# Layer 0 attention in thirds: q and k projected once with exchanged halves, scores as plain fp32 products of two 64-row halves

### What is the reference?

```python
q = (x @ Wq.T)...; k = (x @ Wk.T)...; v = (x @ Wv.T)...      # 16, 4, 4 heads of 64
rot = jnp.concatenate([-x2, x1], axis=-1)                    # halves of a head exchanged
q, k = x * cos + rot * sin                                   # for q and for k
scores = jnp.einsum('bhtd,bhsd->bhts', qi, ki) * mask        # mask: exp(-slope * (t - s)), t >= s
o = jnp.einsum('bhts,bhsd->bhtd', scores, vi) + ...
out = out.reshape(b, s, NH * HD) @ Wo.T
h = gelu(einsum(x, alpha * sign(w1)) + b1, approximate=False)
out = einsum(h, alpha * sign(w2)) + b2
```

### What does the change do?

- Each sequence is handled in three parts ("thirds") instead of eight steps; the FFN's first product and q, k of the next sequence are done one sequence ahead.
- q (four groups of two pairs) and k (once, two units) are projected, copied plain to SBUF by ScalarE, and the 32-row halves of each head are exchanged by four SBUF-to-SBUF transfers; GpSimd multiplies the exchanged copy by sin, VectorE the PSUM result by cos, and VectorE adds them. High and low parts of q and k are gone.
- Scores are plain fp32 products on 64 rows: one side on rows 0 to 63, the other on rows 64 to 127, each of 512 columns, written to two PSUM banks; six such sets per sequence. Masks and value products are 512 columns wide on each side.
- The FFN's first weights are their signs, exact in fp32r, so two products are left of three, and alpha is applied as ScalarE's scale. Norms' last steps move from VectorE to ScalarE, small sums to GpSimd.
- Tables shrink: decay from 128 x 8 x 768 to 128 x 2 x 2 x 4 x 256 values, k's weights by half.

Of the engine programs' bodies (after `def body`) mostly the new lines are shown; their old lines are in the kernel above.

```diff
+            def turn(to, plain, signal):
+
+                for at in range(0, P, HD // 2):
+                    other = at ^ (HD // 2)
+                    sp.dma_start(to[at:at + HD // 2], plain[other:other + HD // 2]).then_inc(signal, 16)
+
+            def turn_q(h, b):
+                wait_apart(sp, (s_zero, 1), (qe_ready, 4 * b + h + 1), (q_ready, 4 * b + h - 1))
+                turn(qr[h % 2], qsb[h % 2], q_turned[h])
+
             def body(b, par, cur, prev, nxt):
-                if nxt:
-
-                    sp.wait_ge(kf_ready, b + 2)
-                    for to, start in ((HD, HD // 2), (HD + HD // 2, 0)):
-                        sp.dma_start(kf[to:to + HD // 2], kf[start:start + HD // 2]).then_inc(kd_ready[1 - par], 16)
+                if cur:
+                    turn_q(3, b)
+                if nxt:
+                    wait_apart(sp, (s_zero, 1), (ke_ready, b + 2), (k_ready, b + 1))
+                    turn(kr, ksb, k_turned)
+                    for h in (0, 1, 2):
+                        turn_q(h, b + 1)
                 if not prev:
...
+            def sines(h, b):
+                pool.wait_ge(q_turned[h], 64 * b + 64)
+                g.tensor_tensor(qr[h % 2][:], qr[h % 2][:], over2(rope_s), ALU.mult).then_inc(qs_ready, 1)
...
+                if cur:
+                    sines(3, b)
+                if nxt:
+                    pool.wait_ge(k_turned, 64 * b + 128)
+                    g.tensor_tensor(kr[:], kr[:], over2(rope_s), ALU.mult).then_inc(ks_ready, 1)
+                    sines(0, b + 1)
+                    sines(1, b + 1)
+                if prev:
+                    wait_apart(pool, (s_c, 1), (agg2, b), (xn2_ready, b - 1))
+                    norm(1, b - 1, pl2, rs2)
+                    rms(b - 1)
+                if prev:
+                    rows = x1[:, bass.ds(2 * b - 2, 2), :]
+                    wait_apart(pool, (s_c, 1), (xn2_ready, b))
+                    g.tensor_tensor(rows, rows, xn2[:], ALU.add).then_inc(xres_ready, 1)
+                if nxt:
+                    sines(2, b + 1)
...
+            def scores(s, b, par):
+
+                unit, part = s // 3, s % 3
+                keys = slice(0, P) if part != 1 else slice(P, S)
+                pairs = slice(4 * unit, 4 * unit + 4) if part == 1 else slice(4 * unit + part, 4 * unit + part + 2)
+                at = slice(P, S) if part == 1 else slice(0, S)
+                reach(pe, mask_ready, 6 * b + s - 1)
+                for side in range(2):
+                    r = slice(side * HD, (side + 1) * HD)
+                    last = t.matmul(bank_s[s % 2][:, side, :], kk[par][r, unit, keys], qf[r, pairs, at], start=True, stop=True)
+                last.then_inc(s_done, 1)
+
+            def values(m, b, par):
+
+                unit, half = m // 2, m % 2
+                pe.wait_ge(mask_ready, 6 * b + (3 * unit + 2 if half == 0 else 3 * unit + 3))
+                reach(pe, ot_ready, 4 * b + m)
+                first, second = pp[3 * unit + 2 * half], pp[3 * unit + 1]
+                own = bank_av[:].rearrange("p (i t) -> p i t", i=2)
+                for side in range(2):
+                    g = 2 * unit + side
+                    t.matmul(bank_av[side * HD:(side + 1) * HD, :], vv[par][:, 0, g * HD:(g + 1) * HD], first[:, side, :],
+                             start=True, stop=False, skip_group_check=True)
+                for side in range(2):
+                    g = 2 * unit + side
+                    last = t.matmul(own[side * HD:(side + 1) * HD, :, P:S], vv[par][:, 1, g * HD:(g + 1) * HD],
+                                    second[:, side, 2 * half * P:2 * (half + 1) * P], start=False, stop=True, skip_group_check=True)
+                last.then_inc(av_done, 1)
+
+            def project_q(h, bank):
+                for i in range(2):
+                    j = 2 * h + i
+                    last = product(bank[:, i * S:(i + 1) * S], wqh[:, j, :], wql[:, j, :], xnTh[:], xnTl[:])
+                last.then_inc(q_done, 1)
+
...
+            def ffn_in(half, bank):
+                for i in range(2):
+                    rows = slice((2 * half + i) * P, (2 * half + i + 1) * P)
+                    t.matmul(bank[:, i * S:(i + 1) * S], sign1[:, rows], xnTh[:], start=True, stop=False)
+                    last = t.matmul(bank[:, i * S:(i + 1) * S], sign1[:, rows], xnTl[:], start=False, stop=True)
+                last.then_inc(f_done, 1)
...
+                if cur:
+                    pe.wait_ge(k_ready, b + 1)
+                    pe.wait_ge(q_ready, 4 * b + 1)
+                    scores(0, b, par)
+                    pe.wait_ge(q_ready, 4 * b + 2)
+                    scores(1, b, par)
+                if prev:
+                    values(2, b - 1, nb)
+                if cur:
+                    pe.wait_ge(gh_ready, 2 * b + 2)
+                    project_q(3, G0)
+                    pe.wait_ge(qc_ready, 4 * b + 3)
+                    reach(pe, lg_ready, b - 1)
+                    for c in range(TPS):
+                        q = slice(c * P, (c + 1) * P)
+                        last = product(G1[:, c * S:(c + 1) * S], xnTh[:, q], xnTl[:, q], wvh[:], wvl[:])
+                    last.then_inc(v_done, 1)
+                if prev:
+                    pe.wait_ge(ot_ready, 4 * b - 2)
+                    mix_heads(0)
+                if nxt:
+                    pe.wait_ge(xn_ready, b + 2)
                     if cur:
+                        pe.wait_ge(qc_ready, 4 * b + 4)
+                    for c in range(TPS):
+                        last = t.transpose(G0[:, c * P:(c + 1) * P], xn[:, c, :], ident[:])
+                    last.then_inc(t_done, 1)
+                if prev:
+                    values(3, b - 1, nb)
+
+                if cur:
+                    pe.wait_ge(q_ready, 4 * b + 3)
+                    scores(2, b, par)
+                    scores(3, b, par)
+                    pe.wait_ge(v_ready, b + 1)
+                    values(0, b, par)
+                if nxt:
+                    pe.wait_ge(xnT_ready, b + 2)
+                    for u in range(UNITS):
+                        last = product(G1[:, u * S:(u + 1) * S], wkh[:, u, :], wkl[:, u, :], xnTh[:], xnTl[:])
+                    last.then_inc(k_done, 1)
+                    project_q(0, G0)
+                    pe.wait_ge(kc_ready, b + 2)
+                    project_q(1, G1)
+                if prev:
+                    pe.wait_ge(ot_ready, 4 * b)
+                    mix_heads(1).then_inc(o_done, 1)
+
+                if cur:
+                    pe.wait_ge(q_ready, 4 * b + 4)
+                    scores(4, b, par)
+                    scores(5, b, par)
+                    values(1, b, par)
+                if nxt:
+                    pe.wait_ge(qc_ready, 4 * b + 5)
+                    ffn_in(0, G0)
+                    pe.wait_ge(qc_ready, 4 * b + 6)
+                    project_q(2, G1)
+                if cur:
+                    pe.wait_ge(gh_ready, 2 * b + 2)
+                    reach(pe, x1a, b)
+                    ffn_out(0, par)
+                if nxt:
+                    pe.wait_ge(gh_ready, 2 * b + 3)
+                    ffn_in(1, G0)
+                if prev:
+                    pe.wait_ge(xn2_ready, b)
+                    if nxt:
+                        pe.wait_ge(qc_ready, 4 * b + 7)
+                    elif cur:
+                        pe.wait_ge(v_ready, b + 1)
+                    else:
+                        pe.wait_ge(lg_ready, b - 1)
+                    for c in range(TPS):
+                        t.transpose(G1[:, c * P:(c + 1) * P], xn2[:, c, :], ident[:])
+                        back = S + (TPS - 1 - c) * P
+                        last = t.transpose(G1[:, back:back + P], xn2[:, c, :], flip[:])
+                    last.then_inc(t2_done, 1)
+                if cur:
+                    ffn_out(1, par)
+                if prev:
+                    pe.wait_ge(x2T_ready, b)
+                    for c in range(TPS):
+                        last = t.matmul(G1[:, c * E:(c + 1) * E], x2T[nb][:, c * P:(c + 1) * P], gate[:], start=True, stop=True)
+                    last.then_inc(lg_done, 1)
...
+            def plain(h, b, bank):
+                act.wait_ge(q_done, 4 * b + h + 1)
+                if isinstance(b, int) and 4 * b + h < 2:
+                    pass
+                else:
+                    act.wait_ge(q_turned[(h - 2) % 4], 64 * b + (64 if h >= 2 else 0))
+                a.activation(qsb[h % 2][:], bank[:].rearrange("p (i t) -> p i t", i=2), ACT.Copy).then_inc(qe_ready, 1)
+
+            def gelu(half, b, par, bank):
+                act.wait_ge(f_done, 2 * b + half + 1)
+                for i in range(2):
+                    k = 2 * half + i
+                    last = a.activation(gh[par][:, k, :], bank[:, i * S:(i + 1) * S], ACT.Gelu, bias=b1[:, k:k + 1], scale=alpha[:, k:k + 1])
+                last.then_inc(gh_ready, 1)
...
+            def mask(s, b):
```

(147 more changed lines are left out.)

382 lines of the change are left out of this document (87 added, 295 removed).

### What did one profiled run look like?

One profiled execution on the slowest core, in us unless ns is written; L12 is line 12 of the kernel. 1 busy time (PEld: TensorE's weight loads), 2 busy tenths in 40 slices (PEclk: granted clock), 3 DMA queues, 4 the chain that ended last, 5 costly groups with the idle time before them and its releaser, 6 DMA issues. The chain is left out here.

```text
span 1916.3 us, 41695 instructions
## 1 busy us (share of the span) xinstructions
PE 1717.6 (90%) x11940; PEld 1373.0 (72%) x11941; DVE 1091.5 (57%) x2338; ACT 1071.1 (56%) x2533; POOL 901.6 (47%) x1074
## 2 busy tenths in 40 slices
PE   1999999999999999999996589969999999899866
PEld 1778787787878787778875356648999999744446
DVE  5687878778787878787784820003333333333354
ACT  1887877778787878777784111114444444322273
POOL 0565655465555556455553277768500000066635
PEclk9999999999999999999998699979999999989989
DMA  6010101011010101010112422211111111199904
GB/s 213 8 40 21 39 19 38 25 33 30 27 33 25 38 19 38 19 38 25 33 30 64 146 88 92 93 58 49 51 47 48 47 47 48 48 309 317 280 22 121
DMA packets 157929, 132.41 MB, mean 69 GB/s; under 512 B 16243, under 2 KB 146677, under 8 KB 157653
## 3 DMA queue, kind: packets, MB, share of 16 engines
q1 hardware_dynamic: 147364, 109.27, 19.4%
q0 software_dynamic: 8320, 17.19, 2.9%
q10 hardware_dynamic: 2208, 5.51, 0.9%
HBM read 80.13 MB, written 43.38 MB: 64 GB/s over the span
## 5 line engine op out<-in xcount | busy, mean ns | idle before, releaser
L418 POOL TENSOR_TENSOR q_stack_low<-q_stack,q_stack_high 128x512 fp32r<-128x512 f32 x256 | 341.7, 1335 | 429.7 <-ACT q_stack_high L555 417.4
L548 ACT ACTIVATE q_twice<-bank_q 64x256 f32<-64x256 f32 x1024 | 387.1, 378 | 136.2 <-PE bank_q L432 127.2
L618 DVE TENSOR_TENSOR probs<-bank_s,decay 128x512 f32<-128x512 f32 (+1 forms) x512 | 280.9, 549 | 62.4 <-PE bank_s L432 55.2
L1120 DVE TENSOR_TENSOR slot_rowsT_low<-bank_rowsT,slot_rowsT_high 128x128 fp32r<-128x128 f32 x136 | 39.6, 291 | 398.7 <-ACT slot_rowsT_high L1103 398.7
L627 DVE TENSOR_TENSOR q_stack<-q_twice,rope_q 128x512 f32<-128x512 f32 x256 | 236.1, 922 | 0.9 <-ACT q_twice L548 0.9
L472 PE MATMUL bank_av<-probs,v_rows 128*64 128x256 f32 (+1 forms) x2048 | 223.0, 339 | 0.0
L430 PE MATMUL bank_s<-q_stack_high,k_twice_high 128*128 128x512 f32 (+1 forms) x512 | 192.8, 376 | 17.0 <-DVE probs L618 12.9
L1099 ACT ACTIVATE silu_a<-bank_a 128x448 f32<-128x448 f32 x136 | 74.0, 544 | 220.6 <-PE bank_g L1064 220.6
L832 PE MATMUL bank_x<-wtap,x2T_back 128*128 128x256 f32 x512 | 135.8, 411 | 51.4 <-DMA x2T_back<-scratch_x2T 35.7
L555 ACT ACTIVATE q_stack_high<-q_stack 128x512 fp32r<-128x512 f32 x256 | 161.8, 632 | 35.5 <-DVE q_stack L627 30.2
L472 PEld LDWEIGHTS bank_av<-probs,v_rows 128*64 128x64 f32 x2048 | 124.2, 136 | 72.1
(11 more groups left out here) (257 smaller groups left out, 3888.5 us busy)
## 6 DMA issues: line engine op xcount, KB each, us to landing
toeplitz<-scratch_kpad SPq DMA_DIRECT2D x32, 1024.0 KB
slot_rows<-scratch_slot_in SPq DMA_DIRECT2D x136, 64.0 KB, 1.8
scratch_slot_out<-slot_result SPq DMA_DIRECT2D x136, 64.0 KB, 1.6
k_twice<-k_twice SPq DMA_DIRECT2D x64, 128.0 KB, 2.3
scratch_x2T<-x2T SPq DMA_DIRECT2D x32, 256.0 KB, 2.1
scratch_slot_in<-zero_rows SPq DMA_DIRECT2D x32, 256.0 KB, 2.3
x<-in_x SPq DMA_DIRECT2D x8, 512.0 KB, 7.1
scratch_h_rows<-h_rows SPq DMA_DIRECT2D x32, 128.0 KB, 1.9
```

Of the source, the lines that this page charges most:

```text
L418: g.tensor_tensor(ql[nq][:], qs[j % 2][:], qh[nq][:].bitcast(F32), ALU.subtract).then_inc(ql_ready, 1)
L548: last = a.activation(qd[(j + 1) % 2][half * HD:(half + 1) * HD, h, :], bank_q[h * HD:(h + 1) * HD, 0:S], ACT.Copy)
L618: v.tensor_tensor(pp[j % 2][:, columns], bank_s[c][:, 0:2 * (S - c * P)], decay[:, j, columns], ALU.mult).then_inc(mask_ready, 1)
```

### What were the times without the change?

| | |
|---|---|
| median of 3 runs | 1919.17 us (1916.98 to 1921.43) |
| the profiled execution | span 1916.3 us |
| TensorE busy in the span | 1717.6 us (90%) |
| VectorE, ScalarE, GpSimd busy | 1091.5, 1071.1, 901.6 us |
| layer 0's weights in, first split | 30.47 us from the start |
| layer 0, 120 to 600 us: TensorE, VectorE, ScalarE, GpSimd busy | 467.7, 378.1, 374.4, 267.5 us; granted clock 1.00 |
| after layer 0, 1150 to 1300 us: TensorE busy | 126.2 us; granted clock 0.90 |

### Faster or slower?

Run time went up by 4.7%.

| | before | after |
|---|---|---|
| median of 4 runs | 1918.08 us (1916.76 to 1921.43) | 2007.17 us (2005.63 to 2008.51) |
| ratio, 95% interval | | 1.0466 (1.0451 to 1.0481) |
| profiled execution, span | 1916.3 us | 2004.1 us |
| one sequence of layer 0 | 30.92 us | 34.05 us |

The kernel is 89 us slower. The last row is the mean distance between two copies of x2T in the trace, of which each sequence has one: from the first to the 30th, divided by 29 (106.4 to 1003.0 us, and 105.3 to 1092.7). The last two distances are left out, since no next sequence is worked on in them and they are shorter. The last copy starts at 1130.1 us for 1041.8, which is 88.3 us later, so the whole loss lies in the loop of layer 0.

A forecast was written before the change was run, and what follows sets the result against it. TensorE bounds layer 0: about 24 us of work plus 4 of waits make about 28 us a sequence, 3 less; times 32 is 96, plus 5 at the start, giving 1818 us, range 1755 to 1895.

The forecast's parts named there:

- The two row halves of the array work at once: Layer 0 scores on TensorE: if row halves run together, a set costs about 0.95 us and scores 5.7, 2.7 less.
- the forecast's 0.47 for one instruction: TensorE scores: a 512-column fp32 instruction takes about 0.47 us, and each product needs two.
- TensorE's work falls by some 4.5 us: TensorE per layer 0 sequence: scores, k projected once, sign weights and wider value products cut 28.4 us to about 24.
- 0.5 forecast: TensorE's value products in layer 0: making them wider saves about 0.5 us a sequence.
- A wait stands in the third part: VectorE waits for k's transfers, delaying residual, second norm, GELU and second FFN product; all waits put at 4 us.
- over 1 us: Exchange of halves in layer 0: issuing four transfers adds over 1 us; the key transfer lands in 2.3 us.
- The clock stays full: TensorE in layer 0: taken at full clock over 120 to 600 us; no term for a slower clock.
- Strongest other way: TensorE scores: row halves run one after the other, scores 11 us, time about 1960 us; slower overall given 0.11.
- 5 us at the start from smaller tables: Start of the kernel: smaller tables save 5 us, added to the 96 us from layer 0.

### Why was the prediction wrong?

**The main cause.** The change took the work off TensorE that it was forecast to take, and lost more than that to one wait in each sequence. In the third part of a sequence TensorE stood idle for 5.4 us for a GELU, behind a chain of in-order queues: transfers of the exchanged k and q, GpSimd's sin products, the second norm behind them, its rows on ScalarE, then the GELU. Towards the end of this wait the granted clock fell to 0.50, and it stayed there for 5 to 10 us behind it. With the same instructions in another order on VectorE and GpSimd, so that the norm no longer waited for the transfers, the kernel took 1771.35 us in place of 2007.17, 236 us less, which is 0.924 of the time before the change.

**The sum for one sequence**, from the busy share of 120 to 600 us and the mean length of the first 29 sequences ("reordered" is the kernel of 1771.35 us):

| | before | changed | changed, reordered |
|---|---|---|---|
| one sequence | 30.92 us | 34.05 us | 26.18 us |
| TensorE busy | 97.4%: 30.1 us | 81.3%: 27.7 us | 93.8%: 24.6 us |
| TensorE idle | 0.8 us | 6.4 us | 1.6 us |
| granted clock | 1.00 | 0.87 | 1.00 |

The changed and the reordered kernel have the same instructions, so the difference of their busy times is what the slow clock costs. Work at full clock fell by 5.6 us (30.1 to 24.6, before rounding 30.13 to 24.56), the slow clock put 3.1 us back (27.7 less 24.6), and idle time grew by 5.6 us: -5.6 + 3.1 + 5.6 is the 3.1 us by which a sequence is longer.

**Point by point.**

- *The two row halves of the array work at once, so that scores fall from 8.4 to 5.7 us:* right. In the changed kernel two sets of products take 1.92 us (602.15 to 604.07), so six take 5.8. The Trainium skill states in "TensorEngine Tiling (Array Packing)", section Key Properties, that different tiles of the array can load weights and multiply in parallel. The trace agrees: one set of four instructions takes 0.96 us, where by the forecast's 0.47 for one instruction four in a row would take 1.9.
- *TensorE's work falls by some 4.5 us, from 28.4 of an adding-up to about 24:* the result was near, 24.6 us, in part by luck. The adding-up had missed 1.7 us of what was there (30.1), and the fall was 1.1 us larger than forecast, so the two errors nearly cancel. Value products now take 1.44 us each (604.07 to 605.51), four of them 5.8 in place of 8 x 0.80, or 0.6 less as against 0.5 forecast.
- *A wait stands in the third part, from k on VectorE through the second norm to the GELU and the second FFN product:* the mechanism was right and named the right instruction, but its size was wrong: 4 us were forecast for all waits, 6.4 measured. Two things were missed. Issuing four transfers was put at "over 1 us" and takes 2.4; the last lands 2.0 us after its own issue, so that GpSimd starts 4.0 us after the first issue (625.00 to 628.97 in the changed kernel). And the norm is held a second time, on GpSimd behind the second sin product, which the forecast did not name. This term is worth 2.4 us a sequence, 70 us. What issuing costs was in the profile before, with 1.17 us for two transfers:

```profile
596.01 1.17 SPq L356 DMA_DIRECT2D k_twice<-k_twice  x2
```

- *The clock stays full:* the step that failed outright, since it was never questioned. The sum took durations at full clock beside a 4 us wait. The rows before showed 1.00 in a kernel whose TensorE idles 0.8 us a sequence, and 0.90 after layer 0 where it is busy for 84%; that was in the profile and should have been a term or a rival. It cost 3.1 us a sequence, some 90 us. Filling the wait with products that nobody reads raised the clock from 0.87 to 0.99 and made the kernel 73 us faster, 1934.24 us. The Trainium skill describes this in "TensorE: Matmul & The Clock Gate", section "HAM oscillation — how this bites in real kernels", for a loop that waits for a DMA in each tile: each tile starts at the slow clock. The trace agrees, with a wait for another engine in place of the DMA: 0.50 behind each wait for the GELU.
- Together: forecast 24 + 4 = 28 us a sequence, measured 24.6 + 6.4 + 3.1 = 34.1. With the long wait taken away by the order of the queues, the change came out better than forecast: 1771.35 us for 1818.
- *Strongest other way, the row halves one after the other, 1960 us:* the kernel did get slower, but not in this way; the row halves work at once.
- *5 us at the start from smaller tables:* 3.1 us where the weights are in (27.35 us for 30.47), of which 1.1 are left at the first copy of x2T (105.3 for 106.4).

**What makes the wait long.** The orders on GpSimd and on VectorE have to change together. With the norm moved ahead of the sin products on GpSimd alone the kernel took 2008.23 us: the wait for the GELU fell to 2.5 us, but the sin products came later, and TensorE waited 3.8 us more at its next products, the transposes, for VectorE's cosines behind the late rotation of q. With the residual sum and the masks moved ahead on VectorE alone it took 2005.68 us: the norm still stood behind the sin products, and the wait was 5.0 us. With both it took 1771.35 us. Two distances in the traces account for the wait. In the changed kernel the residual sum starts 4.9 us behind the start of the output projection (600.27 to 605.12), in the reordered one 2.1 (612.77 to 614.90); and the norm's operations start 2.6 us behind the end of their statistics (606.57 to 609.20), in the reordered one 0.15 (616.36 to 616.51). That is 2.7 and 2.5 us, together the 5.2 by which the wait for the GELU is longer (5.44 for 0.25). With the changed kernel's order, but the exchange of halves and with it the transfers left out, one run took 1755.65 us. So it is the transfers' latency inside two in-order queues, not the transfers' traffic: with all of them back but out of the norm's way, 16 us are lost.

### What carries over to other kernels?

Work off the bounding engine is a gain only if what its in-order partners wait for still comes in time: write down, for each queue, what stands behind an instruction that waits for a transfer, and place the short chain to the critical product ahead of it. When a chain is held in two queues, test both orders together: here each alone gave nothing, both gave 236 us. When a sum leaves TensorE idle for microseconds in one piece, add what the slower clock does to the work behind it: here 3.1 us beside a wait of 5.4.

### What did the hardware show?

- In the changed kernel a wait of TensorE of 5.4 us was followed by a granted clock of 0.50 for some 9 us in the sequence shown (613.3 to 622). In the next one the slow stretch ended sooner, at 652.5 us behind a wait that ended at 647.9: the scores at 652.62 us took 1.99 us again. With GpSimd's order alone, waits of 2.5 and 3.8 us with 0.8 us of products between them also left the clock at 0.88 over 120 to 600 us.
- Added matmuls can make a kernel faster: 20 in each sequence's wait, 4.9 us of work, took a sequence from 34.05 to 31.49 us.
- Issuing an SBUF-to-SBUF transfer of 32 partitions x 2 KB takes 0.61 us on SyncE (2.44 for four), where the stores of x2T and h_rows in the same trace take 0.36 and 0.38.
